# The last step of a layernorm, y times its inverse deviation plus X, on two engines instead of one

## The chip, the cores and the metric

The kernel runs on the 8 cores of one Trainium2 chip, each with its own share of the batch (16 of 128 sequences) and the same program. The metric is the device time in microseconds of the slowest core. A core has five engines that run their own instruction queues and meet at semaphores: TensorE (PE: products and transposes), VectorE (DVE), ScalarE (ACT), GpSimd (POOL), and SyncE (SP), which issues the DMAs.

## The reference

The input x is (128, 64, 256). Four layers are added to it in turn: an attention L0, an attention L1 with cosine similarity, a mixture of experts L2, and an attention L3. An attention, cut to what matters here:

```python
xn  = layernorm(x, g_in)
q   = xn @ Wq                                  # 16 heads of 64; k, v are shared by all heads
sim = einsum(q, k) + bias                      # masked; L1 normalises q and k first
out = softmax(sim) @ v
y   = out.reshape(b, n, 1024) @ Wo
x   = x + (y - mean(y)) * rsqrt(var(y) + eps) * g_out
```

The last line is where the change lies. All of it is float32.

## The kernel before

A core's 1024 rows are 8 tiles of 128 rows (two sequences each); four tiles are a group, and a layer on a group is a unit. The attention units are 0 and 1 (L0), 2 and 3 (L1), 4 and 5 (L3); the experts run between 3 and 4. Each engine has its program written out by hand, in loops over units and their four tiles (`unit(u)`, `step(u, t)`), so the order on an engine is the order of the code and nothing is planned by costs. X stays in SBUF throughout.

A tile goes through the engines like this. TensorE makes the scores (L734). VectorE adds the bias and takes the maximum, in two halves of 8 heads (L1758 and L1763; in L1 the scores are first scaled, L1741, then L1753, L1763). GpSimd subtracts the maximum (`shift`, L1387), ScalarE takes the exponential (L1123), VectorE sums it and takes the reciprocal (`sums`, L1773 and L1776), GpSimd multiplies by it (`normalise`, L1396, output `pr`). TensorE transposes `pr` (L746), ScalarE copies it (L1128, `take_probs`), TensorE multiplies by v (L763, `values`), ScalarE copies that out as `oT` (L1110, `take_out`), TensorE multiplies by Wo (L782), and ScalarE copies the product to `y_sb` (L1118, `take_y`).

The layernorm of y follows three tiles behind: in the step of tile n, VectorE finishes tile n - 3. `y_begin` stands behind the maxima: statistics (L1643, L1646), variance plus eps to `y_in` (L1664), and the centring (L1628), which takes the mean from y and multiplies by g_out, in place. GpSimd raises `y_in` to the power -1/2 (`root`, L1404, behind its two shifts). `y_end` stands behind the sums, at the end of the step: one VectorE operation multiplies the centred y by that root and adds X (`add_y`, L1656, output X). The last tile of a unit counts `x_done`.

The order of VectorE in a step, with the two calls the change touches:

```python
in_turn(score_max(tile, 0)); in_turn(score_max(tile, 1))
if finishes(u, t):
    y_begin(tile - 3)
... in_turn(totals)                       # sums of both halves
if finishes(u, t) and not (t == 2 and late(u)):
    y_end(tile - 3)
```

`finishes` holds for every tile of units 1, 2, 3 and 5 and for the last tile of units 0 and 4: 18 tiles. In units 1 and 2 the next unit's projections come behind the unit and are not spread over its steps (`late`); at t = 2 the last tile of X that the next unit needs is finished in the middle of the sums, followed by its statistics (`x_stats`, `norm_x`, `normalised_x`). The tiles finished there are 3 and 7. At t = 3 of units 1 and 2, VectorE goes on to the low part of the transposed next input (`low_xT`, L1679); in unit 1 a weight preparation (`prepare`, L1567) comes first. In unit 3 the same is done for the experts (`front_low`, L1839). Behind t = 0 of unit 1, ScalarE and VectorE prepare weights of L1 (`prepare`, L1024 and L1567). At tile 4 `pos_bias` (L1556) gives TensorE a result that its next out-projection waits for. In tile 14 GpSimd splits some expert weights behind `normalise` (`split_up_low`, L1443). Of the last unit, the tiles 21 to 23 are finished behind the loop by VectorE alone; tiles 13 to 15 in the experts.

Of the kernel before, what the change touches and what calls it, by code (L numbers as in the profile page):

```python
# [19 lines left out]
TPG = 4  # L20
GW = TPG * P
NG = B * S // GW
# [98 lines left out]
def late(u):  # L121
    return after(u) is not None and not spread(u)
# [17 lines left out]
def nth_root(key):  # L140

    return ROOTS.index(key) + 1
# [14 lines left out]
def shared_x(u):  # L157


    return range(2 if u == 0 else TPG - 1 if late(u - 1) else TPG, TPG)  # L160


def rows(ap, n, offset=0, step=0, tail=None):
# [4 lines left out]
def program(nc, a, out):  # L168
    ctx = ExitStack()
    with ctx:  # L170
# [6 lines left out]
        def sem(name):  # L177
            return ctx.enter_context(nc.semaphore(name))
# [255 lines left out]
        pv_done = sem("pv_done")  # L434
        oT_ready = sem("oT_ready")
        y_done = sem("y_done")
        y_ready = sem("y_ready")
        x_done = sem("x_done")
        tail_done = sem("tail_done")
# [563 lines left out]
        def _(sa):  # L1003
# [109 lines left out]
            def take_y(tile):  # L1113
# [3 lines left out]
                    sa.wait_ge(x_done, u - 1)  # L1117
                nc.scalar.activation(y_sb[:, u % 2, t, :], y_ps[:, 0:D], ACT.Copy).then_inc(y_ready, 1)  # L1118

            def exponentials(tile, half):  # L1120
                heads = slice(half * HALF, (half + 1) * HALF)
                sa.wait_ge(shifted, 2 * tile + half + 1)
                nc.scalar.activation(sc_of(tile)[:, heads, :], sc_of(tile)[:, heads, :], ACT.Exp).then_inc(exp_done, 1)  # L1123
# [6 lines left out]
            def step(u, t):  # L1130
                tile = u * TPG + t
                behind = t if before(u) is None else TPG

                def place(n):
                    for kind, i in PLAIN[t][n] if spread(u) else []:
                        item(u + 1, kind, i)

                if t == 0 and spread(u):
                    for n in range(KC):
                        item(u + 1, "xT", n)  # L1140
                    place_values(u)
                    exponentials(tile, 0)
                    item(u + 1, "kv", 0)
                    exponentials(tile, 1)
                    item(u + 1, "q", 0)
                    for n in range(2, 5):
                        place(n)
                    return
                if tile == 2:
                    pos_exponential(1)  # L1150
                if u == MOE_AFTER - 1 and 1 <= t <= KC:
                    split_high(0, t - 1)
                if t == TPG - 1 and late(u):
                    normalised_x(u + 1, range(shared_x(u + 1)[0]))
                if tile == FILL_TILE:
                    fill_bias(0)
                if behind >= 1:
                    take_probs(tile - 1, 0)
                place(2)
                exponentials(tile, 0)  # L1160
                place(3)
                if behind >= 1:
                    take_probs(tile - 1, 1)
                if tile == FILL_TILE:
                    fill_bias(1)
                exponentials(tile, 1)
                if t == TPG - 1 and late(u):
                    for n in range(KC):
                        item(u + 1, "xT", n)
                if tile == MOE_TILES - 1:  # L1170
                    for i in range(KC):
                        front(0, i)
                if t == 2 and spread(u):
                    place_values(u + 1)
                if behind >= 2:
                    take_y(tile - 2)
                place(4)
                if behind >= 1:
                    for b in range(SEQ):
                        take_out(tile - 1, b)  # L1180

            def unit(u):
                for t in range(TPG):
# [115 lines left out]
        def _(pool):  # L1299
# [99 lines left out]
            def root(key):  # L1399
# [4 lines left out]
                nc.gpsimd.tensor_tensor(result, y_in[:, :] if key[0] == "y" else rs_in[:, 0:n], minus_half[:, 0:n], ALU.pow  # L1404
                                        ).then_inc(root_ready, 1)

            def unit(u):
                if follows_late(u) and UNITS[u][0] == "L1":
                    root(("k", u))
                for t in range(TPG):  # L1410
# [10 lines left out]
                    if t == 2 and late(u):  # L1421
                        root(("x", u + 1))
                    normalise(tile, 1)
                    if tile == MOE_TILES - 2:
                        split_up_low(slice(0, 2))

# [57 lines left out]
        def _(ve):  # L1484
# [141 lines left out]
            def centred(u, t):  # L1626

                own.add(stt(y_sb[:, u % 2, t, :], y_of(u, t), mv[:, t, 0:1], W[UNITS[u][0]]["gout"], ALU.subtract, ALU.mult))  # L1628
# [30 lines left out]
            def y_begin(tile):  # L1659

                u, t = divmod(tile, TPG)
                y_stats(u, t, t, False)
                own.wait()
                ts(y_in[:, :], mv[:, t, 1:2], EPS, None, ALU.add).then_inc(square_ready, 1)  # L1664
                centred(u, t)

            def y_end(tile):

                u, t = divmod(tile, TPG)
                own.wait()  # L1670
                ve.wait_ge(root_ready, nth_root(("y", tile)))
                last = add_y(u, [t])
                if t == TPG - 1:
                    last.then_inc(x_done, 1)

            def low_xT(u, n):
                bank = bank_of(u, "xT", n)
# [102 lines left out]
            def step(u, t):  # L1780
# [25 lines left out]
                    normalised_x(u + 1)  # L1806
                else:
                    in_turn(totals)
                if finishes(u, t) and not (t == 2 and late(u)):
                    y_end(tile - 3)  # L1810
                if t == 0 and spread(u):
                    take_kv(u + 1)
                if u == 1 and t == TPG - 1:
# [196 lines left out]
```

## Time and profile before

| what | value |
|---|---|
| median of 3 runs | 445.19 us (445.14 to 445.63) |
| the profiled execution | 445.42 us |
| its span, slowest core (5) | 443.7 us |
| spans of all cores | 439.8 to 443.7 us |
| busy: PE, DVE, ACT, POOL | 88%, 66%, 47%, 38% of the span |
| mean granted clock, core 5 | 0.973 |
| chain that ended last | PE 55%, DVE 22%, issue 10%, ACT 5%, POOL 4% |
| L1656, the operation that changes | 24 times, 584 ns mean |

The span runs from a core's first to its last instruction; the execution's time is a little longer. A busy share is a mean over stages with different limits, so the stages are read one by one: the chain of waits tells which engine the end waited for in a stretch, the timelines tell what stood in front of an operation. Units 0 and 1 lie between about 49 and 117 us, the L1 units 2 and 3 between 117 and 238, the experts from there to 345, and the L3 units behind.

### The profile page before, as it was taken

What the parts mean: (1) busy time and instruction counts of PE and PEld (TensorE: products, weight loads), DVE (VectorE), ACT (ScalarE), POOL (GpSimd) and SP (SyncE); (2) the same over time, 40 slices, a digit from 0 to 9 for tenths busy, and PEclk for the clock granted to TensorE, in tenths of its full rate; (3) what the DMA queues carried; (4) which work ended last, traced back from release to release, by engine and by line L of the source; (5) the groups of instructions that cost most, each with busy time, mean ns of one, the idle gap of its engine ahead of it and who ended that gap; (6) DMA issues with size and microseconds to landing.
All of it is one profiled execution on the core that took longest, in us unless ns stands there. A gap on an engine that the chain in (4) does not pass through costs nothing.

```text
span 443.7 us, 9311 instructions; the slowest of 8 cores (439.8 to 443.7 us)
## 1 busy us (share of the span) xinstructions
PE 389.4 (88%) x3682; PEld 299.3 (67%) x3682; DVE 290.7 (66%) x644; ACT 210.2 (47%) x382; POOL 167.6 (38%) x242
## 2 busy tenths in 40 slices
PE   4797997898899777899785989999999988999984
PEld 4675765665567554667564768888888876767663
DVE  2636778699715999427997675974655514668862
ACT  1465474455454454664644323423335456564641
POOL 5465254457300564202673170400000203556751
PEclk9698999899999999998998899999999999999999
DMA  7853000320000008400000005600000000000020
GB/s 191 144 108 112 9 2 3 63 94 1 1 0 3 1 3 233 124 1 3 1 1 0 1 0 136 128 1 1 1 1 1 0 1 0 3 2 2 1 73 24
DMA packets 24788, 16.40 MB, mean 37 GB/s; under 512 B 10896, under 2 KB 23976, under 8 KB 24744
## 3 DMA queue, kind: packets, MB, share of 16 engines
q1 hardware_dynamic: 24744, 15.80, 14.5%
q8 instruction: 29, 0.48, 0.4%
q14 instruction: 15, 0.12, 0.1%
HBM read 14.74 MB, written 1.06 MB: 36 GB/s over the span
## 4 chain that ended last, share of the span: by engine, by line
PE 55%; DVE 22%; issue 10%; ACT 5%; POOL 4%; DMA 1%; SPq 1%; ACTq 0%; DVEq 0%; POOLq 0%
PE y_ps L782 9%; PE proj_ps L696 7%; PE pair_ps L696 7%; PE scores_ps L900 6%; DVE den L1773 3%; PE y_ps L930 3%; PE prT_ps L900 3%; PE pv_ps L930 3%; DVE sc L1753 3%; PE pv_ps L900 3%; PE prT_ps L746 3%; DVE sc L1741 2%; PE pv_ps L763 2%; DVE sc L1758 2%; DVE y_sb L1628 2%
## 5 line engine op out<-in xcount | busy, mean ns | idle before, releaser
L1387 POOL TENSOR_TENSOR sc<-sc,mx 128x520 f32<-128x520 f32 x48 | 50.7, 1056 | 115.4 <-DVE mx L1763 115.3
L782 PE MATMUL y_ps<-wo_late,oT 128*128 128x256 f32 x240 | 62.6, 399 | 7.2 <-ACT oT L1110 6.9
L1128 ACT ACTIVATE prT<-prT_ps 128x512 f32<-128x512 f32 x48 | 28.4, 592 | 62.8 <-PE prT_ps L746 62.8
L782 PEld LDWEIGHTS y_ps<-wo_late,oT 128*128 128x128 f32 x240 | 44.6, 199 | 13.7 <-ACT oT L1110 7.0
L1396 POOL TENSOR_TENSOR pr<-sc,rc 128x512 f32<-128x512 f32 x48 | 52.4, 1091 | 0.0
L1123 ACT ACTIVATE sc<-sc 128x520 f32<-128x520 f32 x48 | 30.4, 633 | 22.2 <-POOL sc L1387 22.0
L1773 DVE TENSOR_REDUCE den<-sc 128x8 f32<-128x520 f32 x48 | 32.7, 681 | 11.9 <-ACT sc L1123 11.8
L782 PE MATMUL y_ps<-wo_early,oT 128*128 128x256 f32 x128 | 33.6, 397 | 5.3 <-DVE wo_late L1556 2.2
L1763 DVE TENSOR_REDUCE mx<-sc 128x8 f32<-128x520 f32 x48 | 33.4, 695 | 4.2 <-DVE sc L1758 0.5
L746 PE MATMUL prT_ps<-ident,pr 128*128 128x128 f32 x192 | 30.8, 284 | 5.7 <-POOL pr L1396 4.6
L1404 POOL TENSOR_TENSOR rstd<-rs_in,minus_half 128x4 f32<-128x4 f32 (+2 forms) x12 | 10.2, 851 | 60.9 <-DVE rs_in L1507 60.8
L746 PEld LDWEIGHTS prT_ps<-ident,pr 128*128 128x128 f32 x192 | 22.8, 144 | 14.9 <-POOL pr L1396 6.2
L734 PEld LDWEIGHTS scores_ps<-kT,qT 64*64 64x64 f32 x1536 | 27.2, 135 | 6.8 <-issue 5.3
L782 PEld LDWEIGHTS y_ps<-wo_early,oT 128*128 128x128 f32 x128 | 23.4, 197 | 9.7 <-DVE wo_late L1556 2.5
L763 PE MATMUL pv_ps<-prT,vv 64*64 64x512 f32 x192 | 26.1, 614 | 3.5 <-ACT prT L1128 2.1
L734 PE MATMUL scores_ps<-kT,qT 64*64 64x64 f32 x1536 | 26.9, 219 | 0.0
L1086 ACT ACTIVATE qT<-pair_ps 128x512 f32<-128x512 f32 x28 | 16.7, 597 | 19.7 <-PE pair_ps L696 19.6
L1242 ACT ACTIVATE hid_high<-qT 128x512 fp32r<-128x512 f32 x20 | 12.6, 629 | 26.8 <-PE y_ps L930 18.7
L1758 DVE TENSOR_TENSOR sc<-scores_ps,bias_late 128x512 f32<-128x512 f32 x16 | 11.0, 686 | 20.1 <-PE scores_ps L734 20.1
L1110 ACT ACTIVATE oT<-pv_ps,vectors_late 128x512 f32<-128x512 f32 x32 | 20.3, 687 | 5.5 <-PE pv_ps L763 5.5
L696 PE MATMUL pair_ps<-xT_even_high,wq_high 128*128 128x512 f32 x56 | 19.8, 436 | 1.8 <-ACT qT L1086 1.8
L1899 DVE TENSOR_TENSOR hid_low<-qT,hid_high 128x512 fp32r<-128x512 f32 x20 | 14.3, 715 | 7.4 <-ACT hid_high L1242 7.2
(356 smaller groups left out, 924.4 us busy)
## 6 DMA issues: line engine op xcount, KB each, us to landing
wq_landing<-in_L_cond_Wq SPq DMA_DIRECT2D x3, 1024.0 KB, 7.0
X<-in_x SPq DMA_DIRECT2D x4, 256.0 KB, 5.0
wo_early<-in_L_cond_Wo SPq DMA_DIRECT2D x1, 1024.0 KB, 9.4
wo_late<-in_L_cond_Wout SPq DMA_DIRECT2D x1, 1024.0 KB, 8.6
wo_early<-in_L_cond_w_down SPq DMA_DIRECT2D x1, 1024.0 KB, 7.7
wq_landing<-in_L_cond_w_gate SPq DMA_DIRECT2D x2, 512.0 KB, 9.6
qT<-in_L_cond_w_up SPq DMA_DIRECT2D x2, 512.0 KB, 8.5
wo_late<-in_L_cond_Wo SPq DMA_DIRECT2D x1, 1024.0 KB, 8.7
```

Source lines behind the costliest of these rows:

```text
L696: last = nc.tensor.matmul(out_bank, lhsT, rhs, start=(i == 0), stop=(i == len(steps) - 1))
L734: last = nc.tensor.matmul(scores_ps[b * S:(b + 1) * S, s * NP + n, :], qT[rows_of, par, n, t * P + b * S:t * P + (b + 1) * S], kT[rows_of, ...
L746: last = nc.tensor.transpose(prT_ps[:, n, :], pr[:, half * NP // 2 + n].rearrange("p s j -> p (s j)"), ident[:, :])
L763: last = nc.tensor.matmul(pv_ps[r * DH:(r + 1) * DH, b], vv[s * S:(s + 1) * S, u % 2, t, b, :], prT[s * S:(s + 1) * S, :, b * S:(b + 1) * ...
L782: last = nc.tensor.matmul(y_bank(tile), oT[:, tile % 2, n, :], w["wo"][:, n, :], start=(n == 0), stop=(n == NP - 1))
L900: last = nc.tensor.matmul(bank, lhsT, rhs, start=(n == 0), stop=(n == len(steps) - 1))
L1123: nc.scalar.activation(sc_of(tile)[:, heads, :], sc_of(tile)[:, heads, :], ACT.Exp).then_inc(exp_done, 1)
L1128: nc.scalar.activation(prT[:, part, :], prT_ps[:, :, :], ACT.Copy).then_inc(prT_ready, 1)
L1387: nc.gpsimd.tensor_tensor(sc_of(tile)[:, heads, :], sc_of(tile)[:, heads, :], mx[:, heads].unsqueeze(2).to_broadcast([P, HALF, S + 1]), AL ...
L1396: nc.gpsimd.tensor_tensor(pr[:, :, half, :], sc_of(tile)[:, heads, 0:S], rc[:, heads].unsqueeze(2).to_broadcast([P, HALF, S]), ALU.mult).t ...
L1763: nc.vector.tensor_reduce(mx[:, heads], sc_of(tile)[:, heads, :], AX_X, ALU.max).then_inc(max_ready, 1)
L1773: own.add(nc.vector.tensor_reduce(den[:, heads], sc_of(tile)[:, heads, :], AX_X, ALU.add))
```

## The change

For 16 of the 18 tiles the one VectorE operation of `y_end` becomes two. ScalarE multiplies the centred y by the root, in place, at the end of its step (`scale_y`, behind both copies of `oT`), waiting for the centring (`y_centred`) and the root. GpSimd adds the result to X (`add_y`), behind both products `pr` of the tile, waiting for ScalarE (`y_scaled`). Tiles 3 and 7, on which the next unit's x hangs, stay with VectorE. The centring counts its own semaphore, `y_begin` waits for the previous tile's root before it writes `y_in` again, and where the last tile of a unit is added by GpSimd, GpSimd counts `x_done`.

```diff
--- before.py
+++ after.py
@@ -160,6 +160,25 @@
     return range(2 if u == 0 else TPG - 1 if late(u - 1) else TPG, TPG)
 
 
+def needs_x(u, t):
+
+    return t == 2 and late(u)
+
+
+ENDED = [tile for tile in range(LAST_TILE) if tile + 3 <= LAST_TILE and finishes(*divmod(tile + 3, TPG))]
+SCALED = [tile for tile in ENDED if not needs_x(*divmod(tile + 3, TPG))]
+
+
+def nth_y(tile):
+
+    return ENDED.index(tile) + 1
+
+
+def nth_scaled(tile):
+
+    return SCALED.index(tile) + 1
+
+
 def rows(ap, n, offset=0, step=0, tail=None):
 
     return bass.AP(ap.tensor, offset, [[step, n]] + tail)
@@ -434,6 +453,8 @@
         pv_done = sem("pv_done")
         oT_ready = sem("oT_ready")
         y_done = sem("y_done")
+        y_centred = sem("y_centred")
+        y_scaled = sem("y_scaled")
         y_ready = sem("y_ready")
         x_done = sem("x_done")
         tail_done = sem("tail_done")
@@ -1116,6 +1137,14 @@
                 if u >= 2:
                     sa.wait_ge(x_done, u - 1)
                 nc.scalar.activation(y_sb[:, u % 2, t, :], y_ps[:, 0:D], ACT.Copy).then_inc(y_ready, 1)
+
+            def scale_y(tile):
+
+                u, t = divmod(tile, TPG)
+                sa.wait_ge(y_centred, nth_y(tile))
+                sa.wait_ge(root_ready, nth_root(("y", tile)))
+                y = y_sb[:, u % 2, t, :]
+                nc.scalar.activation(y, y, ACT.Copy, scale=rstd[:, t:t + 1]).then_inc(y_scaled, 1)
 
             def exponentials(tile, half):
                 heads = slice(half * HALF, (half + 1) * HALF)
@@ -1178,6 +1207,8 @@
                 if behind >= 1:
                     for b in range(SEQ):
                         take_out(tile - 1, b)
+                if finishes(u, t) and not needs_x(u, t):
+                    scale_y(tile - 3)
 
             def unit(u):
                 for t in range(TPG):
@@ -1404,6 +1435,15 @@
                 nc.gpsimd.tensor_tensor(result, y_in[:, :] if key[0] == "y" else rs_in[:, 0:n], minus_half[:, 0:n], ALU.pow
                                         ).then_inc(root_ready, 1)
 
+            def add_y(tile):
+
+                u, t = divmod(tile, TPG)
+                x = X[:, (u % NG) * TPG + t, :]
+                pool.wait_ge(y_scaled, nth_scaled(tile))
+                last = nc.gpsimd.tensor_tensor(x, x, y_sb[:, u % 2, t, :], ALU.add)
+                if t == TPG - 1:
+                    last.then_inc(x_done, 1)
+
             def unit(u):
                 if follows_late(u) and UNITS[u][0] == "L1":
                     root(("k", u))
@@ -1421,6 +1461,8 @@
                     if t == 2 and late(u):
                         root(("x", u + 1))
                     normalise(tile, 1)
+                    if finishes(u, t) and not needs_x(u, t):
+                        add_y(tile - 3)
                     if tile == MOE_TILES - 2:
                         split_up_low(slice(0, 2))
 
@@ -1661,17 +1703,19 @@
                 u, t = divmod(tile, TPG)
                 y_stats(u, t, t, False)
                 own.wait()
+                if tile:
+                    ve.wait_ge(root_ready, nth_root(("y", ENDED[ENDED.index(tile) - 1])))
                 ts(y_in[:, :], mv[:, t, 1:2], EPS, None, ALU.add).then_inc(square_ready, 1)
-                centred(u, t)
+                stt(y_sb[:, u % 2, t, :], y_of(u, t), mv[:, t, 0:1], W[UNITS[u][0]]["gout"], ALU.subtract, ALU.mult
+                    ).then_inc(y_centred, 1)
 
             def y_end(tile):
 
                 u, t = divmod(tile, TPG)
                 own.wait()
+                ve.wait_ge(y_centred, nth_y(tile))
                 ve.wait_ge(root_ready, nth_root(("y", tile)))
-                last = add_y(u, [t])
-                if t == TPG - 1:
-                    last.then_inc(x_done, 1)
+                add_y(u, [t]).then_inc(x_done, 1)
 
             def low_xT(u, n):
                 bank = bank_of(u, "xT", n)
@@ -1806,8 +1850,6 @@
                     normalised_x(u + 1)
                 else:
                     in_turn(totals)
-                if finishes(u, t) and not (t == 2 and late(u)):
-                    y_end(tile - 3)
                 if t == 0 and spread(u):
                     take_kv(u + 1)
                 if u == 1 and t == TPG - 1:
```

## Rows read from the trace of the kernel before

**Rows 1.** The chain of waits, 138 to 180 us: shares by engine and line.
```profile
...
by line: issue 24.6%; DVE sc L1753 16.4%; DVE sc L1741 13.0%; DVE den L1773 10.6%; DVE y_sb L1628 6.5%; DVE stats L1643 4.1%; POOL pr L1396 2.7%; POOL rstd L1404 2.5%; PE pair_ps L696 2.3%; PE pv_ps L711 2.1%; DVE mv L1646 1.8%; DVE xT_even
...
```

**Rows 2.** Timeline of VectorE, an L1 unit: start us, us, engine, line, operation.
```profile
...
155.26 0.76 DVE L1628 SCALAR_TENSOR_TENSOR y_sb<-y_sb,mv,vectors_early 128x256 f32<-128x256 f32 x1
...
157.47 0.20 DVE L1776 RECIPROCAL rc<-den 128x8 f32<-128x8 f32 x1
157.59 0.72 DVE L1656 SCALAR_TENSOR_TENSOR X<-y_sb,rstd,X 128x256 f32<-128x256 f32 x1
158.23 0.68 DVE L1741 TENSOR_TENSOR sc<-scores_ps,qr 128x512 f32<-128x512 f32 x1
159.01 0.75 DVE L1753 TENSOR_TENSOR sc<-sc,bias_late 128x512 f32<-128x512 f32 x1
...
165.08 0.47 DVE L1656 SCALAR_TENSOR_TENSOR X<-y_sb,rstd,X 128x256 f32<-128x256 f32 x1
...
170.91 0.69 DVE L1753 TENSOR_TENSOR sc<-sc,bias_late 128x512 f32<-128x512 f32 x1
...
```

**Rows 3.** Timeline of GpSimd, same stretch; in brackets idle before and its releaser.
```profile
...
154.69 1.06 POOL L1387 TENSOR_TENSOR sc<-sc,mx 128x520 f32<-128x520 f32 x1 [1.36 <-DVE mx L1763]
155.70 0.72 POOL L1404 TENSOR_TENSOR rstd<-y_in,minus_half 128x1 f32<-128x1 f32 x1
...
156.99 1.04 POOL L1396 TENSOR_TENSOR pr<-sc,rc 128x512 f32<-128x512 f32 x1
...
158.03 1.18 POOL L1396 TENSOR_TENSOR pr<-sc,rc 128x512 f32<-128x512 f32 x1
160.57 1.06 POOL L1387 TENSOR_TENSOR sc<-sc,mx 128x520 f32<-128x520 f32 x1 [1.36 <-DVE mx L1763]
...
```

**Rows 4.** Timeline of ScalarE, unit 1.
```profile
...
87.30 0.69 ACT L1024 ACTIVATE wkv_high<-wkv_landing,vectors_late 128x128 fp32r<-128x128 f32 x2
...
106.72 1.58 ACT L1056 ACTIVATE xn<-X,shift_x,rstd 128x256 f32<-128x256 f32 x3 [2.09 <-DVE shift_x L1613]
...
```

**Rows 5.** Timeline of GpSimd, the second L1 unit.
```profile
...
229.88 1.72 POOL L1443 TENSOR_TENSOR up_low<-qT,up_high 128x512 fp32r<-128x512 f32 x1
...
```

**Rows 6.** Timeline of VectorE, the second L1 unit.
```profile
...
231.90 1.26 DVE L1753 TENSOR_TENSOR sc<-sc,bias_late 128x512 f32<-128x512 f32 x1
...
```

**Rows 7.** Timeline of TensorE, four stretches.
```profile
...
78.76 1.55 PE L782 MATMUL y_ps<-wo_early,oT 128*128 128x256 f32 x4 [2.20 <-DVE wo_late L1556]
...
95.29 1.14 PE L734 MATMUL scores_ps<-kT,qT 64*64 64x64 f32 x64
...
116.66 0.74 PE L696 MATMUL proj_ps<-xT_even_high,wkv_high 128*128 128x512 f32 x2 [0.98 <-DVE xT_even_low L1679]
...
238.93 0.47 PE L863 MATMUL proj_ps<-xT_even_high,wtT_high 128*128 128x512 f32 x1 [3.80 <-DVE xT_even_low L1839]
...
```

**Rows 8.** Timeline of VectorE, end of unit 0 and unit 1.
```profile
...
76.52 0.48 DVE L1656 SCALAR_TENSOR_TENSOR X<-y_sb,rstd,X 128x256 f32<-128x256 f32 x1
...
89.12 1.28 DVE L1567 SCALAR_TENSOR_TENSOR wq_low<-wq_landing,vectors_late,wq_high 128x1024 fp32r<-128x1024 f32 x1 [0.69 <-ACT wq_high L1024]
...
96.18 0.72 DVE L1656 SCALAR_TENSOR_TENSOR X<-y_sb,rstd,X 128x256 f32<-128x256 f32 x1
...
113.30 0.72 DVE L1656 SCALAR_TENSOR_TENSOR X<-y_sb,rstd,X 128x256 f32<-128x256 f32 x1
113.95 2.06 DVE L1567 SCALAR_TENSOR_TENSOR wq_low<-wq_landing,vectors_late,wq_high 128x1024 fp32r<-128x1024 f32 x1
...
```

**Rows 9.** Timeline of GpSimd, end of unit 1.
```profile
...
112.70 1.04 POOL L1396 TENSOR_TENSOR pr<-sc,rc 128x512 f32<-128x512 f32 x1
...
```

**Rows 10.** Timeline of ScalarE, last L3 unit.
```profile
...
409.82 0.60 ACT L1128 ACTIVATE prT<-prT_ps 128x512 f32<-128x512 f32 x1 [2.52 <-PE prT_ps L746]
...
```

**Rows 11.** Stretches: us, busy of PE, PEld, DVE, ACT, POOL (instructions), granted clock, DMA, GB/s.
```profile
...
80.00:82.00 2.00, 2.00 (x6) 1.43 (x6) 1.45 (x5) 0.00 (x0) 1.73 (x2) 0.50 0.07 17
...
242.00:244.00 2.00, 2.00 (x9) 1.99 (x10) 0.90 (x4) 0.11 (x1) 0.00 (x0) 0.50 0.00 0
...
```


## The prediction

> **What bounds the kernel now.** I read the table of cores first: the spans lie between 439.8 and 443.7 us and the last core to finish is core 5, whose trace is used below. Its profiled execution took 445.42 us, 1.72 more than the span; the median of the runs shown is 445.19, so the sum is made against 445.42 and a quarter of a microsecond is the difference between the two. Next I read the chain of waits, stage by stage, because the operation that moves stands in four attention units with different limits. In the two L1 units the chain is nearly all VectorE: score operations (L1753, L1741), sums, the centring, and X (L1656) among them, and GpSimd and TensorE have a few per cent [rows 1]. In the last L3 unit the chain is TensorE and ScalarE's copy of oT, and VectorE waits for scores: taking work from it there gives nothing. In the L0 unit that finishes tiles 1 to 4 it changes from tile to tile. So I read the timelines of VectorE and GpSimd together, then the points where TensorE waits for VectorE.
>
> **What the removed operation costs.** X starts 0.12 behind the start of the last reciprocal and the next step's first operation starts 0.64 behind X [rows 2]. It lasts 0.72 here and 0.47 at 165.08, where GpSimd is idle as it starts. The rest is a wait: pr of the first half runs from 156.99 to 158.03 [rows 3], and X ends at 158.31, which is 0.47 behind 157.84. So a VectorE operation that reads two tensors from SBUF stands still while a GpSimd operation reads, until some 0.14 to 0.2 before the latter's end. It holds in the other direction too: the second pr, behind X, lasts 1.18 where the first takes 1.04. L1753 (two SBUF inputs) is 0.69 alone, at 170.91, and 0.75 while that pr ends (159.21 less 0.14, plus 0.69, is its end, 159.76). Who is next when both wait is seen at the centring: it waits from 155.26 for the shift that ends at 155.75, and ends at 156.02; the root queued right behind the shift takes 0.72, so the waiting VectorE operation went first.
>
> **Each part of the change.**
>
> *The price on the new engines.* ScalarE's multiplication is 128x256 f32, SBUF to SBUF, with a scale per partition: three such (L1056) take 1.58, so 0.53 each [rows 4]. GpSimd's 128x256 sum does not occur before. From below it is half of the 128x512 product's 1.04, 0.52 [rows 3]; from above the whole 128x512 difference of two full tensors (L1443), 1.72 with its wait for VectorE in it [rows 5]. I take 0.6, by the nearer row, and keep both ends. The Trainium skill's page "GPSIMD Engine Reference" (Engine selection) speaks against the move: a two-input elementwise operation is about twice as slow on GpSimd as on VectorE and belongs on VectorE. By its 4497 ns for 2048 elements the sum would come out at an estimated 0.56, no other than mine; the rows decide by whether GpSimd has that time, below.
>
> *Where GpSimd has it.* The sum stands behind the second pr, and the next step's shift is queued behind it; exponentials and sums wait for that shift. GpSimd idles 1.36 ahead of the shift at 160.57 [rows 3].
>
> *Four plain L1 steps (8 to 9, 9 to 10, 12 to 13, 13 to 14).* Without X, L1741 starts at 157.59 and L1753 asks 0.78 later, at 158.37. The second pr, no longer held by X, runs from 158.03 for 1.04 to 159.07 and lets L1753 in at 158.93; it ends at 159.62, against 159.76. So of 0.64 only 0.14 is left: what X no longer waits for, L1753 does. The GpSimd sum waits for L1753 and ends at about 159.48 + 0.6 = 160.08; the shift wants to start at 160.43, so there is room up to a price of 0.95. 4 x 0.14 = **0.56**.
>
> *Step 14 to 15.* GpSimd also has a 128x512 split here, and the shift behind it held the second L1753 to 1.26 [rows 5, 6]. This step is the one shown, 70.71 later: its first L1753 ended at 230.47 and let the split in at 230.33, which ended at 231.60, 1.27 behind. Now L1753 ends at 230.33, the sum at 230.79, the split at 232.06. The second L1753, asking at 231.76, is then the one that waits when the split lets go at 231.92, and goes ahead of the shift: 232.61 against 233.16. **0.55.**
>
> *Ends of units 2 and 3.* Behind X come the low parts of xT, which read PSUM and one SBUF tensor and so wait for no GpSimd, and TensorE waits for them, 3.80 in all at the second place [rows 7]. X's 0.64 is won twice: **1.28**.
>
> *End of unit 1.* Behind X (113.30) stands L1567, two SBUF inputs, 1.28 alone, 2.06 here since the second pr got in first [rows 8]. Without X it asks at 113.30, gets in when the first pr (112.70, 1.04) [rows 9] lets go at 113.60 and ends at 114.88, not 116.01; pr and the sum behind it have until the next unit. The xT copies come 1.1 earlier, but TensorE waited only 0.98 for them [rows 7]: **0.95**.
>
> *Tile 3 to 4.* X (0.48, less the 0.08 in which the next operation overlaps it) lies ahead of the scores and of L1556, for which TensorE waits 2.20 [rows 7, 8]: **0.40**.
>
> *Tile 4 to 5: a loss.* ScalarE multiplies behind its copies of oT and ahead of the weight preparation that starts at 87.30 [rows 4]; VectorE waits for that preparation (0.69 at 89.12), and the next tile's score work stands behind it [rows 8]. The multiplication's 0.53 is inserted, nothing covers it: **-0.50**.
>
> *Tile 5 to 6.* X at 96.18 goes, but the scores that follow are ready only at 95.29 + 1.14 = 96.43 [rows 7, 8]: 0.64 less 0.25 and a handover of 0.04, **0.35**. Here the shift may wait for the sum by 0.2; the second shift, which counts, does not.
>
> *At nothing.* Five X in units 4 and 5 go from a waiting VectorE; ScalarE's multiplication there lies in the 2.52 it idles ahead of the probabilities [rows 10]. If that cover were gone, 0.53 a step would be lost. Its waits, for the centring (156.02 in the step shown) and the root (156.42), are over when it comes to them, since the oT copies stand ahead; queued behind it are the next tile's probabilities and exponentials. The extra wait ahead of y_in (at most a handover, 0.07) lies under the centring, which waits for the shift anyway. x_done moves to GpSimd for tiles 11 and 19; its readers come a step or a unit later. Tiles 3 and 7 stay on VectorE. The only DMAs that hang on this are the last weights and the first half's store, late by a fraction of a microsecond and far from the end.
>
> Sum: 0.56 + 0.55 + 1.28 + 0.95 + 0.40 - 0.50 + 0.35 = 3.59. From 445.42 that is 441.8, from the median 441.6; I say **441.7**.
>
> **Rivals.**
>
> *GpSimd keeps the port.* If its sum starts ahead of the waiting L1753, L1753 ends at 159.07 - 0.14 + 0.6 + 0.69 = 160.22, 0.46 late, in four steps; step 14 to 15 loses 0.1; L1567 waits for the second pr and gains 0.1. With the 0.25 of tiles 3 to 6 and the 1.28: -1.84 - 0.1 + 0.1 + 0.25 + 1.28 = -0.3, so 445.7: no change. The Trainium skill ("SBUF — State Buffer", Who interferes with whom) has the pair of ports as a lock that whoever comes first holds for a whole instruction; it does not say who is next of two that wait. Against it: the centring that went ahead of the root.
>
> *The sum is dear, and the shift waits: the slower side.* Beyond 0.95 every plain L1 step loses the excess, step 14 to 15 loses all above 0.6, tile 6 all above 0.72. 4(d - 0.95) + (d - 0.6) + (d - 0.72) reaches 3.59 at d = 1.45: from there on the kernel is slower. At 1.72 it loses 5.2, so 447.0. For it: only that the 128x256 form is not in the trace. Against: 1.04 for twice the elements.
>
> *The clock is spared.* TensorE is at 0.50 of its clock, 1.2 GHz, in 80 to 82 and 242 to 244 [rows 11], after idling 2.20 and 3.80 [rows 7]. The change shortens these by 0.4 and about 1.2. If it stays at 2.4 GHz, each window gives back 1.0 at least: 440.7 with one, 439.7 with both, lower if the neighbours count. But the slowest of eight cores has to be spared.
>
> *Half of it.* TensorE or ScalarE is ready later than I think at the unit ends, and 1.28 + 0.95 shrink to a few tenths: 443.6.
>
> **How the numbers follow.** Forecast 0.58, with its own range 440.6 to 443.0; clock spared 0.17; half 0.08; GpSimd keeps the port 0.10; dear sum 0.07. The range 438.8 to 445.0 takes in the clock and most of the unchanged case and leaves out the dear sum. A measurement of this kernel can tell 0.2%, 0.9 us: faster 0.58 + 0.17 + 0.08 = 0.83, same 0.10, slower 0.07.
>
> **What would show it.** Right: L1753 of a step's first half grows from 0.75 towards 1.25, the second pr shrinks to 1.04, GpSimd's sum is listed behind L1753 and ends before the next shift asks; L1 steps shorten by 0.1 to 0.2, no more; L1567 at the end of unit 1 falls below 1.7; ScalarE's preparation in tile 4 starts half a microsecond later behind its oT. Wrong: a shift released by GpSimd's own queue and not by mx, L1753 above 1.3, or L1 steps 0.6 shorter, in which case the port costs less than I read.

## The result and the profile after

The changed kernel takes **442.33 us** (median; 440.98 to 442.62), the kernel before on the same chip 445.16: a ratio of 0.9929, 95% interval 0.9907 to 0.9951. Forecast were 441.7 and a range from 438.8 to 445.0. The profiled execution took 442.62, its slowest core is now core 2 with a span of 440.9. Line numbers have moved by up to 44: L1785, L1797 and L1807 are the old L1741, L1753 and L1763; L1609 is L1567, L1698 (X on VectorE) L1656, L1418 (L1387) the shift, L1427 (L1396) pr, and L1485 the split of expert weights that stood on L1443. New are L1147, ScalarE's multiplication, and L1443, which is now GpSimd's sum.

The step that answers to [rows 2, 3], VectorE and then GpSimd (start us, us, engine, line, operation; in brackets idle before and its releaser):

```profile
148.31 0.20 DVE L1820 RECIPROCAL rc<-den 128x8 f32<-128x8 f32 x1
148.43 0.68 DVE L1785 TENSOR_TENSOR sc<-scores_ps,qr 128x512 f32<-128x512 f32 x1
149.22 1.25 DVE L1797 TENSOR_TENSOR sc<-sc,bias_late 128x512 f32<-128x512 f32 x1
150.50 0.70 DVE L1807 TENSOR_REDUCE mx<-sc 128x8 f32<-128x520 f32 x1
151.11 0.68 DVE L1785 TENSOR_TENSOR sc<-scores_ps,qr 128x512 f32<-128x512 f32 x1
152.27 0.69 DVE L1797 TENSOR_TENSOR sc<-sc,bias_late 128x512 f32<-128x512 f32 x1 [0.47 <-DVE sc L1785]
```

```profile
147.83 1.04 POOL L1427 TENSOR_TENSOR pr<-sc,rc 128x512 f32<-128x512 f32 x1
...
148.87 1.05 POOL L1427 TENSOR_TENSOR pr<-sc,rc 128x512 f32<-128x512 f32 x1
149.88 1.18 POOL L1443 TENSOR_TENSOR X<-X,y_sb 128x256 f32<-128x256 f32 x1
151.28 1.06 POOL L1418 TENSOR_TENSOR sc<-sc,mx 128x520 f32<-128x520 f32 x1 [0.22 <-DVE mx L1807]
```

Where X stood there is nothing, and L1797 has grown from 0.75 to 1.25: it starts at 149.22 and stands still until the second pr (over at 149.92) lets go. That pr has shrunk from 1.18 to 1.05. The sum, listed 1.18 long, waits in its turn for L1797 and is over before the shift, which still waits for the maximum (0.22 idle, where it was 1.36).

To find where the time went I measured, on every core, from the start of one tile's first maximum (L1763, now L1807) to the next tile's. This table is worked out from the timelines of VectorE; "the end" is the end of its last operation. The times are medians of the eight cores, and outside 4 to 5 and 15 to 16 the eight agree on the difference within 0.1, but for single cores from 0 to 1 and from 5 to 6. In 4 to 5 and in 15 to 16 TensorE's clock differs from core to core, so there the cores with the same clock in both kernels are compared:

```
tile to tile   before   after - before   predicted
3 to 4           9.57      -0.45           -0.40
4 to 5          11.72      +0.40           +0.50   cores with full clock in both
5 to 6           6.50      -0.27           -0.35
6 to 7          10.10      +0.06            -
7 to 8          35.50      -1.02           -0.95
8 to 9           8.29      -0.13           -0.14
9 to 10          8.30      -0.06           -0.14
10 to 11        11.84      +0.06            -
11 to 12        33.98      -0.67           -0.64
12 to 13         8.30      -0.15           -0.14
13 to 14         8.29      -0.13           -0.14
14 to 15, 16   143.34      -1.07           -1.19   cores with reduced clock in both
18 to 19         8.49      +0.27            -
19 to 20         7.30      +0.06            -
23 to the end   19.47      -0.13            -
sum                        -3.23           -3.59
```

The rest is TensorE's clock. Spans and mean clock after:

```profile
core 0: 438.8 us, clock 0.981
core 1: 433.8 us, clock 0.988
core 2: 440.9 us, clock 0.973
...
core 7: 434.1 us, clock 0.988
```

Before, 4 to 5 took 11.72 on two cores and 13.3 to 13.4 on six; after, 12.12 on four and 13.8 on four. Before, 15 to 16 took 135.0 on all eight; after, 134.1 on six and 131.3 on cores 1 and 7. So the clock fell on fewer cores and the spans of cores 1 and 7 came down by 6.6 and 7.1. Core 2 fell in both places, as cores 0, 5 and 6 did, and it was the last to reach tile 3 (68.5, the others 65.1 to 66.5): it kept the end. TensorE at the entry of the experts, on core 2 and then on core 1:

```profile
232.88 1.09 PE L784 MATMUL pv_ps<-prT,vv 64*64 64x512 f32 x8 [0.71 <-ACT prT L1157]
235.93 0.47 PE L884 MATMUL proj_ps<-xT_even_high,wtT_high 128*128 128x512 f32 x1 [1.96 <-DVE xT_even_low L1881]
...
239.91 1.06 PE L767 MATMUL prT_ps<-ident,pr 128*128 128x128 f32 x4
240.76 3.22 PE L803 MATMUL y_ps<-wo_late,oT 128*128 128x256 f32 x8
```

```profile
228.60 1.09 PE L784 MATMUL pv_ps<-prT,vv 64*64 64x512 f32 x8 [0.71 <-ACT prT L1157]
231.64 0.48 PE L884 MATMUL proj_ps<-xT_even_high,wtT_high 128*128 128x512 f32 x1 [1.96 <-DVE xT_even_low L1881]
...
234.53 0.60 PE L767 MATMUL prT_ps<-ident,pr 128*128 128x128 f32 x4
234.96 1.89 PE L803 MATMUL y_ps<-wo_late,oT 128*128 128x256 f32 x8
```

The 3.80 idle of [rows 7] is 1.96 now, on both. It has not shrunk by 1.84: 0.71 of idle time stands ahead of the eight products by v (L784) now, where there was none, so the two gaps together are 1.13 shorter. The stretches over the out-projection (the number behind the brackets is the granted clock) show core 2 at 1.2 GHz and core 1 at 2.4:

```profile
240.00:242.00 2.00, 2.00 (x8) 1.78 (x7) 1.58 (x6) 0.60 (x1) 0.00 (x0) 0.50 0.00 0
```

```profile
236.00:238.00 2.00, 2.00 (x13) 1.74 (x13) 0.44 (x1) 0.67 (x2) 0.00 (x0) 1.00 0.00 0
```

### The profile page after: what moved, and what is told of

It reads as the page before. It is cut to its first block, busy times and chain, and to the rows that moved or that the text cites. A ratio compares the mean times of both kernels' runs of the same rounds, so it can differ in the third digit from the quotient of the medians.

```text
span 440.9 us, 9343 instructions; the slowest of 8 cores (433.8 to 440.9 us)
## 1 busy us (share of the span) xinstructions
PE 389.1 (88%) x3675; PEld 299.6 (68%) x3682; DVE 284.3 (64%) x628; ACT 216.4 (49%) x398; POOL 181.2 (41%) x258
## 4 chain that ended last, share of the span: by engine, by line
PE 56%; DVE 21%; issue 9%; POOL 4%; ACT 4%; DMA 1%; SPq 1%; another core or an unknown queue 1%; ACTq 0%; DVEq 0%; POOLq 0%
PE y_ps L803 9%; PE proj_ps L717 7%; PE pair_ps L717 7%; PE scores_ps L921 6%; DVE sc L1797 4%; PE pv_ps L951 4%; PE y_ps L951 3%; PE prT_ps L767 3%; PE prT_ps L921 3%; PE pv_ps L921 3%; DVE den L1817 3%; DVE sc L1785 2%; PE pv_ps L784 2%; PE scores_ps L755 2%; DMA wo_late<-in_L_cond_wg 1%
## 5 line engine op out<-in xcount | busy, mean ns | idle before, releaser
L1418 POOL TENSOR_TENSOR sc<-sc,mx 128x520 f32<-128x520 f32 x48 | 51.1, 1067 | 103.8 <-DVE mx L1807 103.6
L803 PE MATMUL y_ps<-wo_late,oT 128*128 128x256 f32 x240 | 61.1, 391 | 7.6 <-ACT oT L1131 7.0
L803 PEld LDWEIGHTS y_ps<-wo_late,oT 128*128 128x128 f32 x240 | 43.5, 195 | 13.7 <-ACT oT L1131 7.1
L1427 POOL TENSOR_TENSOR pr<-sc,rc 128x512 f32<-128x512 f32 x48 | 51.5, 1073 | 0.0
L1807 DVE TENSOR_REDUCE mx<-sc 128x8 f32<-128x520 f32 x48 | 33.4, 695 | 4.3 <-DVE sc L1802 0.5
L784 PE MATMUL pv_ps<-prT,vv 64*64 64x512 f32 x192 | 26.1, 614 | 4.2 <-ACT prT L1157 2.4
```

Source lines behind the costliest of these rows:

```text
L784: last = nc.tensor.matmul(pv_ps[r * DH:(r + 1) * DH, b], vv[s * S:(s + 1) * S, u % 2, t, b, :], prT[s * S:(s + 1) * S, :, b * S:(b + 1) * ...
L803: last = nc.tensor.matmul(y_bank(tile), oT[:, tile % 2, n, :], w["wo"][:, n, :], start=(n == 0), stop=(n == NP - 1))
L1418: nc.gpsimd.tensor_tensor(sc_of(tile)[:, heads, :], sc_of(tile)[:, heads, :], mx[:, heads].unsqueeze(2).to_broadcast([P, HALF, S + 1]), AL ...
L1427: nc.gpsimd.tensor_tensor(pr[:, :, half, :], sc_of(tile)[:, heads, 0:S], rc[:, heads].unsqueeze(2).to_broadcast([P, HALF, S]), ALU.mult).t ...
L1807: nc.vector.tensor_reduce(mx[:, heads], sc_of(tile)[:, heads, :], AX_X, ALU.max).then_inc(max_ready, 1)
```

## The experiments

All build on the changed kernel unless said otherwise; in the cuts of edits, ... marks lines left out. Ratios are against the kernel before. The medians move by about 1 us with the cores on which the clock falls, so each reading rests on the tile-to-tile times.

**X of six tiles back on VectorE.**

```diff
 def needs_x(u, t):
-    return t == 2 and late(u)
+    return (t == 2 and late(u)) or u * TPG + t == 4 or u * TPG + t >= 19
...
                 else:
                     in_turn(totals)
+                if finishes(u, t) and needs_x(u, t) and not (t == 2 and late(u)):
+                    y_end(tile - 3)
```

In `y_end`, `x_done` is counted for the last tile of a unit alone.

> The changed kernel, but the X of tile 1 and of tiles 16 to 20 stays the one VectorE operation behind the sums. Theory A (tile 4 to 5 lost 0.40 to ScalarE's multiplication ahead of the weight preparation, and the 0.27 lost from tile 18 to 19 comes from the units that no longer have a reason to change): tile 4 to 5 wins back 0.40, 18 to 19 wins back 0.27, all else as in the changed kernel: 442.3 - 0.7 = 441.6. Rival B (18 to 19 hangs on something that the L3 edits don't touch): 441.9. Rival C (the loss at tile 4 is the clock's): nothing comes back, 442.3.

Measured: 440.78, ratio 0.9905 (0.9889 to 0.9920). Against the kernel before, 4 to 5 and 18 to 19 are now 0.00: theory A's numbers, and C falls. (A's reason for 18 to 19, the change in the last units, is refuted two runs below.) 9 to 10 came back too, to -0.14, which was not expected, and the tail gave its 0.13 back.

**ScalarE's multiplication left out.** The call of `scale_y` goes, and GpSimd waits for `y_centred`.

> The changed kernel without ScalarE's multiplication: GpSimd adds the centred y without its inverse deviation, so that factor is left out. Theory A: tile 4 to 5 wins back 0.40, and 18 to 19 its 0.27 if ScalarE's late oT copy there is due to its own added instruction; nothing elsewhere: 441.6. Rival B (ScalarE isn't the cause at 18 to 19): 441.9. Rival C (the loss at tile 4 is the clock's): 442.3.

Measured: 440.46 (0.9906; 0.9886 to 0.9925). 4 to 5 and 18 to 19 are 0.00 as well, so ScalarE's instruction is what lost both. How it can cost at 18 to 19, where the first multiplication of unit 4 (tile 16, in the step of tile 19) has not come yet, this run does not say.

**The last five tiles alone back on VectorE** (`needs_x` with `u * TPG + t >= 19`).

> The changed kernel, but tiles 16 to 20 alone keep X on VectorE; units 4 and 5 then hold nothing of the change. Theory A (place in ScalarE's stream of instructions, which is the same as in the changed kernel up to tile 18): tile 18 to 19 is still 0.27 longer than in the kernel before, 19 to 20 is not, the tail gives back its 0.13: 442.4. Rival B (ScalarE's multiplication there): 18 to 19 as in the kernel before, 442.1.

Measured: 441.30 (0.9905; 0.9888 to 0.9922). 18 to 19 is +0.27 again, 19 to 20 is 0.00 and the tail 0.01 longer than before: theory A, B falls. ScalarE's copy of oT in that step, in the kernel before, the changed one and this one (all core 2):

```profile
380.77 1.27 ACT L1110 ACTIVATE oT<-pv_ps,vectors_late 128x512 f32<-128x512 f32 x2 [0.48 <-PE pv_ps L763]
```

```profile
380.54 1.27 ACT L1131 ACTIVATE oT<-pv_ps,vectors_late 128x512 f32<-128x512 f32 x2 [0.76 <-PE pv_ps L784]
```

```profile
375.69 1.27 ACT L1131 ACTIVATE oT<-pv_ps,vectors_late 128x512 f32<-128x512 f32 x2 [0.76 <-PE pv_ps L784]
```

The copy starts 0.28 late though unit 4 holds nothing of the change there; what stands ahead of it in ScalarE's stream is the same as in the changed kernel. The DMA queues show a fetch of instructions 0.6 behind it, in 381.0 to 381.3 of the changed kernel:

```profile
q14 instruction: 1, 0.01, 11.6%
```

The kernel before has none on this queue between 378 and 386. But a fetch as such costs nothing: with X of six tiles, or of tile 1 alone, back on VectorE this queue shows one here too, and 18 to 19 loses nothing. What would count, then, is where in the stream it falls. That the copy stood at the end of a block of instructions is inferred: the trace does not say for which engine a fetch is. The Trainium skill ("Runtime: NRT & Kernel Launch", Instruction fetch mechanics) has each engine fetch its stream block by block by itself and the crossing mostly hidden; here, by this reading, one on ScalarE cost 0.28.

**GpSimd adds one column of 256.**

```diff
-                last = nc.gpsimd.tensor_tensor(x, x, y_sb[:, u % 2, t, :], ALU.add)
+                last = nc.gpsimd.tensor_tensor(x[:, 0:1], x[:, 0:1], y_sb[:, u % 2, t, 0:1], ALU.add)
```

> The changed kernel, but GpSimd adds one column of 256, so the residual is left out but for that column. Theory A (GpSimd has the time: the sum ends ahead of the shift, which waits for the maximum): the plain L1 steps don't change by more than 0.05 each, tile 6 wins at most 0.2: 442.1 to 442.3. Rival B (the sum holds VectorE's second port or the shift): the L1 steps shorten by 0.3 to 0.6 each and the unit ends too: 439 to 440.5.

Measured: 441.84 (0.9922; 0.9899 to 0.9946). No plain L1 step moved by more than 0.02: theory A, GpSimd has the time. Tile 6 won nothing, and 15 to 16 lost 0.39, which neither theory had. GpSimd in the step of tile 14, changed kernel and this one:

```profile
227.79 1.19 POOL L1443 TENSOR_TENSOR X<-X,y_sb 128x256 f32<-128x256 f32 x1
228.94 1.27 POOL L1485 TENSOR_TENSOR up_low<-qT,up_high 128x512 fp32r<-128x512 f32 x1
230.17 2.52 POOL L1418 TENSOR_TENSOR sc<-sc,mx 128x520 f32<-128x520 f32 x2
```

```profile
223.35 0.64 POOL L1443 TENSOR_TENSOR X<-X,y_sb 128x1 f32<-128x1 f32 x1
223.95 1.27 POOL L1485 TENSOR_TENSOR up_low<-qT,up_high 128x512 fp32r<-128x512 f32 x1
225.17 1.06 POOL L1418 TENSOR_TENSOR sc<-sc,mx 128x520 f32<-128x520 f32 x1
```

The 0.64 is mostly wait, as the long sum's 1.18 is: by itself, where no L1797 stands beside it, the sum of one column takes 0.19 (ten of the sixteen, on every core).

```profile
173.99 0.19 POOL L1443 TENSOR_TENSOR X<-X,y_sb 128x1 f32<-128x1 f32 x1 [0.21 <-ACT y_sb L1147]
```

With the long sum the split still runs when the second L1797 asks; L1797 goes next (0.95) and the shift waits. With the short one the shift is in first, and L1797, at 225.37, takes 1.40. So the order in which the two ask is worth some 0.4 here.

**Every sum twice.**

```diff
+                linked(nc.gpsimd.tensor_tensor(x, x, y_sb[:, u % 2, t, :], ALU.add))
                 last = nc.gpsimd.tensor_tensor(x, x, y_sb[:, u % 2, t, :], ALU.add)
```

> The changed kernel with every GpSimd sum done twice (y is added twice). Theory A (room up to 0.95 ahead of the shift; one sum is 0.73, two are 1.46): each of the four plain L1 steps loses 0.5, step 14 to 15 and tile 6 lose 0.7 each, the unit ends and the L3 units nothing: 442.3 + 3.4 = 445.7. Rival B (the shift has more room than the timeline shows, or doesn't decide): 442.5. Rival C (the second sum also keeps the second L1753, which has two SBUF inputs, from starting): 0.7 more a step than A, 448.5.

Measured: 445.25 (1.0001; 0.9988 to 1.0015). GpSimd (core 3):

```profile
147.30 1.18 POOL L1443 TENSOR_TENSOR X<-X,y_sb 128x256 f32<-128x256 f32 x1
148.56 0.73 POOL L1444 TENSOR_TENSOR X<-X,y_sb 128x256 f32<-128x256 f32 x1
149.24 1.06 POOL L1418 TENSOR_TENSOR sc<-sc,mx 128x520 f32<-128x520 f32 x1
```

The shift follows without idling; the maximum had ended at 148.61. Against the changed kernel four steps lose 0.46 to 0.55, and 6 to 7 loses 1.17 where 0.7 was expected. The share of the step of tile 14, whose split stands behind the sums, shows from 15 to 16: 0.80 on the cores with the same loss of clock in both (134.9 for 134.1). There the second L1797 is 1.74 long, 0.94 before, and all eight cores fall, where two had been spared. The ends of units 1 and 2 lose nothing, units 4 and 5 0.05 at most. That is theory A, and the rival of the dear sum as the prediction put it: 0.73 fits into the room, 1.46 does not.

**L1797 with one SBUF input.**

```diff
-   own.add(tt(sc_of(tile)[:, heads, 0:S], sc_of(tile)[:, heads, 0:S], bias[:, heads, :], ALU.add))
+   own.add(ts(sc_of(tile)[:, heads, 0:S], sc_of(tile)[:, heads, 0:S], 1.0, None, ALU.mult))
```

> The changed kernel with the addition of the bias to the L1 scores (two SBUF inputs) replaced by a multiplication by 1 with one SBUF input: the bias of the L1 layer is left out. Theory A (of the 0.64 that X took, 0.5 came back as the wait of this operation for GpSimd's product, through the port that two SBUF inputs need): the first of a step is no longer 1.25 but its own time of 0.7 or less, the second no longer 0.98; the L1 steps shorten by 0.55 + 0.3, six steps and two unit ends: some 6 us, 436.5. Rival B (the wait is for something else that GpSimd or the order of the queue sets): the operation is still 1.25 long or idles as much ahead of it, steps within 0.1 of the changed kernel, 442.

Measured: 437.18 (0.9819; 0.9802 to 0.9837), near theory A's number, but not by its reason. VectorE:

```profile
145.78 0.98 DVE L1797 TENSOR_SCALAR sc<-sc 128x512 f32<-128x512 f32 x1
...
148.56 0.43 DVE L1797 TENSOR_SCALAR sc<-sc 128x512 f32<-128x512 f32 x1 [0.48 <-DVE sc L1785]
```

Alone the operation takes 0.43; beside pr it is 0.98, so it still waits 0.55, just as 1.25 is 0.69 and 0.56. The L1 steps are 0.53 shorter because the operation is (0.26 a half). Seven steps of 0.53 and some 0.25 at each of two unit ends make 4.2; the rest of the 5.2 is the clock and the start of the slowest core, which differ from run to run. One input is not enough to get out of the wait.

**The maximum once more in L1797's place.**

```diff
-   own.add(tt(sc_of(tile)[:, heads, 0:S], sc_of(tile)[:, heads, 0:S], bias[:, heads, :], ALU.add))
+   own.add(nc.vector.tensor_reduce(mx[:, heads], sc_of(tile)[:, heads, :], AX_X, ALU.max))
```

> The changed kernel with the addition of the bias to the L1 scores replaced by the row maximum taken once more, so the bias of the L1 layer is left out. Both operations are 0.69 long by themselves; the maximum reads one SBUF tensor and was 0.69 beside GpSimd's operations too. Theory A (the operations that wait for GpSimd are those with two SBUF inputs and the 0.43 one-input form, which was 0.98 in the run before; a reduction needs no second port): the first of a step is 0.69, not 1.25, the second 0.69, not 0.98, and GpSimd's sum is 0.73 behind it, not 1.18; the L1 steps shorten by 0.85, six steps and the unit ends: 435.5. Rival B (whatever stands there waits while GpSimd's product runs): 1.25 and 0.98 as now, 442.

Measured: 435.41 (0.9767; 0.9732 to 0.9802). VectorE and GpSimd:

```profile
152.68 0.69 DVE L1797 TENSOR_REDUCE mx<-sc 128x8 f32<-128x520 f32 x1
...
154.81 0.69 DVE L1797 TENSOR_REDUCE mx<-sc 128x8 f32<-128x520 f32 x1
```

```profile
152.34 1.04 POOL L1427 TENSOR_TENSOR pr<-sc,rc 128x512 f32<-128x512 f32 x1
153.34 0.72 POOL L1443 TENSOR_TENSOR X<-X,y_sb 128x256 f32<-128x256 f32 x1
```

An operation of the same 0.69 does not wait beside the same pr, and the sum behind it takes 0.72, not 1.18. From first L1785 to first L1785 the steps of tiles 13 and 14 go from 8.16 to 7.31 (before the change 8.29). The same holds of 8 to 9 and 12 to 13; 9 to 10 is 0.56 shorter, 10 to 11 and 11 to 12 are 0.28 shorter, less than expected, and the expected median came with the help of the clock: five of the eight cores fell in neither place. It is not the 128x512 result that makes an operation wait: L1785, which writes one too, from PSUM and one SBUF tensor, is 0.68 at 148.43 above, beside pr. So it is the kind of VectorE operation that decides, and the wait of L1797 for GpSimd's product is shown to be what took back 0.5 of X's 0.64. That the two wait for a port is not seen in a trace. The Trainium skill ("SBUF — State Buffer", Who interferes with whom) says it in full: besides two SBUF inputs, the fast forms of one-input operations take the pair that GpSimd uses, and a reduction does not. Both runs agree.

**TensorE's idle time filled.** Products of the 128x128 identity with itself that write a free bank (`warm_up`), ten and twelve of them:

```diff
                 place(1)
+                if tile == 4:
+                    warm_up(10)
...
                 end = MOE_TILES
+                warm_up(12)
                 front(0, 2)
```

> The changed kernel with idle TensorE time filled by 128x128 products into a free bank: ten at tile 4 (1.75 idle in the changed kernel) and twelve at the entry of the experts (1.96 idle). Theory A (the clock falls because TensorE idles there): every core stays at 2.4 GHz in both places; tile 4 to 5 is 12.1 on every core where it is 13.8 on cores that fell, tile 15 to the first tile behind the experts 131.3 where it is 134.1; the slowest core loses 1.7 + 2.8: 437.9, and the eight spans lie within 2 us. Rival B (cores 1 and 2 of the changed kernel idled the same 1.96 and only one fell, so idling doesn't decide): as many cores fall as before, 442. Rival C (the products hold up the work behind them): 443.

Measured: 438.13 (0.9833; 0.9817 to 0.9848). All eight cores: 12.53 from 4 to 5, 131.95 from 15 to 16. No core falls in either place: theory A. The products were too many: twelve, two passes each, took 2.94 where 1.96 was idle, and the two places held up the work behind them by 0.4 and 0.7:

```profile
231.24 2.94 PE L612 MATMUL prT_ps<-ident 128*128 128x128 f32 x24
233.94 0.48 PE L886 MATMUL proj_ps<-xT_even_high,wtT_high 128*128 128x512 f32 x1
```

**The same, and X of tile 1 on VectorE** (`needs_x` with `u * TPG + t == 4`).

> As the kernel with the filled TensorE time, and the X of tile 1 alone stays the one VectorE operation. Theory A (the 0.27 of tile 18 to 19 and the 0.08 of tile 9 to 10 hang on where a block of instructions ends on ScalarE and on VectorE, which three instructions fewer, one more, move): 4 to 5 wins back 0.40, 18 to 19 its 0.27 although the units 4 and 5 hold the change as before, 9 to 10 its 0.08: 437.9 - 0.75 = 437.2. Rival B (18 to 19 loses because ScalarE multiplies in units 4 and 5): 437.4 with 18 to 19 still 0.27 longer. Rival C (the clock falls all the same): 441.5.

Measured: 437.53 (0.9825; 0.9809 to 0.9841). 4 to 5 is 0.40 shorter than in the run before, 18 to 19 is back to 0.00 with units 4 and 5 changed as before, and 9 to 10 at -0.14. Theory A; with three instructions fewer on ScalarE and one more operation on VectorE both stalls are gone from where they cost. The 0.47 that VectorE idles at 152.27 above is then gone.

**Six and seven products.**

> The changed kernel with six products at tile 4 and seven at the entry of the experts, not ten and twelve. Theory A (twelve took 2.94 where 1.96 was idle, and ten 2.50 where 1.75 was; six take 1.5 and seven 1.75 and hold up nothing, the clock still stays): tile 4 to 5 is 12.1, not 12.5, 15 to 16 is 131.3, not 131.9: 437.1. Rival B (a quarter of a microsecond of idling is enough for some cores to fall): these cores at 13.8 or 134, the slowest 439 to 441.

Measured: 437.95 (0.9834; 0.9813 to 0.9856). 12.12 and 131.27 on all eight cores, as theory A has it, but not the 437.1: the core that ends last reached tile 3 at 68.4, the others between 64.9 and 67.3, a spread that the kernels before and after show too (65.6 to 68.1, 65.1 to 68.5).

**Six and seven products, X of tile 1 on VectorE.**

> As the run with six and seven products, and the X of tile 1 stays on VectorE: tile 4 to 5 wins back 0.40, 18 to 19 0.27, 9 to 10 0.08, which makes 436.4. Rival: some cores fall to 1.2 GHz, 438 to 440.

Measured: **437.40** (0.9818; 0.9799 to 0.9838), faster than both kernels. 4 to 5 is 11.72 on all eight, 15 to 16 131.3, 18 to 19 is 0.00. The last microsecond of the expectation went at tile 5: on seven cores 5 to 6 is 0.1 to 3.2 longer than on the shortest. On the worst, core 3:

```profile
84.61 1.10 PE L662 MATMUL proj_ps<-bias_late,reverse 128*128 128x512 f32 x2 [2.18 <-issue]
...
85.54 3.18 PE L803 MATMUL y_ps<-wo_early,oT 128*128 128x256 f32 x8
```

TensorE idles 2.18 ahead of the product that reads bias_late, and is at 1.2 GHz behind it (granted clock 0.50 in 86 to 88). It waits for a DMA: the last of the four transfers that bring bias_late is issued at 78.9 and lands 5.6 later, at 84.5, and on each of the eight cores the product starts 0.09 behind that landing. A core that is faster through tile 4 only waits longer for it; in no run did a core that had fallen at tile 4 lose anything here.

**The kernel before, filled** (eight and fourteen products).

> The kernel before with products in TensorE's idle time: eight at tile 4 (2.20 idle, a product 0.125 for each of its two passes) and fourteen at the entry of the experts (3.80 idle). Theory A (the clock falls because of the idling, and the change is worth the same without it): every core at 2.4 GHz in both places, 445.3 - 1.7 - 2.8 = 440.8; the change on top of it is then the sum of its own steps, 3.2. Rival B (the products hold up the work behind them by as much as the clock gives): 443 or more.

Measured: 442.51 (0.9945; 0.9928 to 0.9962), where theory A had 440.8. 4 to 5 is 11.72 and 15 to 16 132.2 on all eight: both falls are gone. But at the end of unit 2 three cores fell instead and lost 1.55; core 7 there:

```profile
178.00:180.00 2.00, 2.00 (x6) 1.56 (x5) 0.00 (x0) 0.43 (x1) 0.00 (x0) 0.50 0.19 54
```

From tile 3's first maximum to the end the least disturbed core takes 368.84 here and 365.63 with the change and six and seven products: 3.21 less, against the 3.23 of the table.

## Why the prediction came out as it did

*The method of the sum held.* Its terms add up to 3.59; the same places measure 3.55. That they agree so closely is in part luck: single terms are off by up to 0.12, both ways. L1753 was worked out to start at 158.37 and end at 159.62, 1.25 long, and 1.25 is what each plain L1 step shows. The end of unit 1 went as forecast by the lock: L1609 gets in ahead of the second pr.

```profile
113.38 1.52 DVE L1609 SCALAR_TENSOR_TENSOR wq_low<-wq_landing,vectors_late,wq_high 128x1024 fp32r<-128x1024 f32 x1
```

2.06 before [rows 8], 1.52 now, and 1.02 won where 0.95 stood. In tile 4 ScalarE's multiplication is in front of the weight preparation, as said:

```profile
86.02 1.27 ACT L1131 ACTIVATE oT<-pv_ps,vectors_early 128x512 f32<-128x512 f32 x2 [0.49 <-PE pv_ps L784]
87.18 0.51 ACT L1147 ACTIVATE y_sb<-y_sb,rstd 128x256 f32<-128x256 f32 x1
87.58 0.68 ACT L1045 ACTIVATE wkv_high<-wkv_landing,vectors_late 128x128 fp32r<-128x128 f32 x2
```

It takes 0.51 but starts 0.11 before oT ends and the preparation 0.11 before it ends, so it costs 0.40, not 0.50; leaving it out gave exactly that back. 5 to 6 gave 0.27 for 0.35: on core 2 the scores end at 96.71 and VectorE starts at 96.83, a handover of 0.12 where 0.04 stood in the sum. The term that failed among the plain steps is 9 to 10, 0.06 for 0.14: not the wait for GpSimd, but VectorE's stall of 0.47, which went when X of tile 1 alone was moved back to VectorE.

*The price of the sum was mis-sized, and it mattered in one place.* 0.6 was taken from rows of other shapes; it is 0.73. One column takes 0.19, and the 128x512 split, which reads two full tensors, 1.27, so an estimate from these two is 0.19 for any sum and 2.1 ns for each further column, which gives the 0.73. Halving a row leaves out half of the fixed part, and the row halved was pr's 1.04, of which one input is broadcast; the prediction had the split's 1.27 in its step of tile 14. What decided was the room of 0.95, and doubling the sum confirmed it. In the step of tile 14, where the prediction let everything above 0.6 be lost, the 0.13 shows: the second L1797 is 0.95 long where the forecast had 0.85, and 14 to 16 gave 1.07 for 1.19.

*What the sum left out* is 0.32 net: 18 to 19 (+0.27), three times 0.06, less 0.13 in the tail. "At nothing" was wrong for units 4 and 5: ScalarE's time was covered, as argued, but the copy of oT at 18 to 19 came late, by the runs above because of where it stood in ScalarE's stream (inferred). Of the 0.06, those at 6 to 7 and 10 to 11 were in every run with the change. The trace shows where they lie: X of tiles 3 and 7 starts 0.18 behind the start of the reciprocal ahead of it, where it was 0.12 before. All that is new there is the wait of `y_end` for the centring, which the prediction did not count; no run took it away, so that it is the cause is inferred. The 0.06 at 19 to 20 was in every run in which the last tiles were changed, and its cause stays open.

*The clock.* TensorE's idle time shrank as forecast, by 0.45 at tile 4 and by 1.13 at the experts (0.4 and about 1.2 were said). The rival that spares the clock had 0.17. Counting both places on eight cores, fourteen of sixteen fell before and ten after, so it came true in four, but not on the slowest core, which is what it was said to need. So of the 3.23 the slowest core shows 2.8 (443.7 to 440.9): it also reached tile 3 0.4 later than core 5 did before. Holding the clock in both places took the median down by a further 4.2 to 4.4.

*The other rivals.* GpSimd keeps the port: wrong, L1797 goes before the queued sum in all five steps where both wait, on every core. Half of it: wrong, the ends of units 1 and 2 gave 1.02 and 0.67.

## What to carry to other kernels

Work taken from VectorE beside a busy GpSimd is won only where the next VectorE operation doesn't have to wait for GpSimd in its place: of 0.64, only 0.14 a step was left here. Read the operation behind the one that goes, not only the one that goes, and price an added operation where nothing stands beside it, since a listed time can be mostly wait. Count an added instruction on every engine whose stream it lengthens, then compare tile to tile, since a few tenths can be lost in a unit that the change doesn't touch. And where the slowest of eight cores counts, look at the clock of every core: a few products in TensorE's idle time took off 4.2 to 4.4 us on top of a rearrangement that had given 2.8 (2.6 on the kernel before, where three cores fell in another place instead).

## What the chip showed that was not expected

- On GpSimd a 128x1 sum takes 0.19 by itself and is listed as 0.64 where it waits for VectorE; a 128x256 sum takes 0.73 and is listed as 1.18; a 128x512 difference takes 1.27 (with one input broadcast, a product, 1.04).
- A one-input multiplication in place, 0.43 alone, waits for GpSimd (0.98); a reduction of the same block, 0.69, doesn't.
- After the same 1.96 idle of TensorE core 1 stayed at 2.4 GHz and core 2 fell to 1.2. What tells them apart stays open; with the 0.2 left there by seven products none of eight fell. Ahead of the product that waits for bias_late, 2.18 idle was followed by 1.2 GHz, and up to 1.74 on the other seven cores was not.
- Filling two places moved the fall to a third one on three cores of the kernel before.
